# Order of the second router, the shared expert's first tiles and VectorE's shared products

### What does this kernel compute?

```python
def L1_ffn(x, Wr, rb, W1, W2, W3, Ws1, Ws2, Ws3):        # x: the normalised residual stream
    logits = jnp.einsum('bsd,de->bse', x, Wr) * SCALE
    _, idx = jax.lax.top_k(logits + rb, 2)
    w = softmax(jnp.take_along_axis(logits, idx, axis=-1))
    w_full = jnp.sum(one_hot(idx, 8) * w[..., None], axis=-2)
    h = jnp.einsum('bsd,edh->bseh', x, W1) * silu(jnp.einsum('bsd,edh->bseh', x, W3))
    out = jnp.einsum('bsed,bse->bsd', jnp.einsum('bseh,ehd->bsed', h, W2), w_full)
    hs = (x @ Ws1) * silu(x @ Ws3)                        # the shared expert
    return out + hs @ Ws2

x = L0_attn_x                                             # (16, 256, 128)
xn = layernorm(x)
x = x + L0_attn(xn) * silu(L0_ffn(xn))                    # softmax attention, top-1 of 8 experts
xn = layernorm(x)
x = x + L1_attn(xn) * silu(L1_ffn(xn))                    # rotated attention with decay, top-2 of 8 experts
```

### What does the change do?

On TensorE the products `up(0)` and `up(1)`, which stood among the last turns and router products, are issued behind the last router product. `rank` is issued behind `down(1)`, before behind `down(2)`. On VectorE `mult_up(0)` stands behind the first `one_hot`, `mult_up(1)` behind the second, and each later one a stage on: eight of them (0 to 7) stand ahead of the first positions, before ten (0 to 9); 8 follows the first positions, 9 the second, and 10 the last small step. No instruction is added or removed.

```diff
--- before.py
+++ after.py
@@ -238,13 +238,13 @@
                 router(pe, g - 1)
             if g < NG - 2:
                 keep_warm(pe)
-            else:
-                up(pe, g - NG + 2)
         router(pe, NG - 1)
+        up(pe, 0)
+        up(pe, 1)
         for i in own:
-            if i == 3:
+            down(pe, i)
+            if i == 1:
                 rank(pe)
-            down(pe, i)
             if i + 2 in own:
                 up(pe, i + 2)
             if i + 2 == SHARED0 - 1:
@@ -395,15 +395,14 @@
                                  in1=R.rb[:].unsqueeze(1).to_broadcast(per_tile), op0=ALU.mult, op1=ALU.add
                                  ).then_inc(s["sel_ok"], 1)
         dve.wait_ge(s["sel_ok"], 1)
+        one_hot(R.pick[0], sel[:])
         mult_up(0)
-        one_hot(R.pick[0], sel[:])
-        mult_up(1)
         step(dve.scalar_tensor_tensor(out=sel[:], in0=R.pick[0][:], scalar=-BIG, in1=sel[:],
                                       op0=ALU.mult, op1=ALU.add))
         one_hot(R.pick[1], sel[:])
+        mult_up(1)
         dve.tensor_tensor(mask_bf[:].rearrange("p e t -> p (e t)").rearrange("p (t e) -> p t e", e=E),
                           R.pick[0][:], R.pick[1][:], ALU.add).then_inc(s["mask_ok"], 1)
-        mult_up(2)
         dve.wait_ge(s["logits_ok"], 1)
         for n in range(2):
             step(dve.tensor_tensor(hit[:], R.logits[:], R.pick[n][:], ALU.mult))
@@ -411,7 +410,7 @@
         step(dve.tensor_tensor(best[:], top_logit[0], top_logit[1], ALU.max))
         for n in range(2):
             dve.tensor_tensor(top_logit[n], top_logit[n], best[:], ALU.subtract).then_inc(s["diff_ok"], 1)
-        mult_up(3)
+        mult_up(2)
         dve.wait_ge(s["ranked"], 1)
         step(dve.tensor_copy(count1[:, 1:E * NT + 1], p_r[:, E * NT:2 * E * NT]))
         step(dve.tensor_tensor_scan(flat(upto[:]), count1[:, 0:E * NT], R.zeros[:], 0.0, ALU.add, ALU.add))
@@ -427,7 +426,7 @@
                                       op0=ALU.add, op1=ALU.subtract))
         step(dve.scalar_tensor_tensor(out=held[:, c], in0=held[:, f], scalar=1.0 - 2 * P, in1=held[:, a],
                                       op0=ALU.add, op1=ALU.subtract))
-        mult_up(4)
+        mult_up(3)
         step(dve.tensor_tensor(over, held.unsqueeze(2).to_broadcast(starts),
                                R.tile_start[:].unsqueeze(1).to_broadcast(starts), ALU.is_gt))
         step(dve.tensor_reduce(tiles, over, X, ALU.add))
@@ -435,7 +434,7 @@
         step(dve.tensor_scalar(kept[:, 1:E + 1], kept[:, 1:E + 1], float(LAST), float(SLOTS), ALU.min, ALU.mult))
         step(dve.tensor_tensor(kept_rows, kept[:, 1:E + 1], kept[:, 0:E], ALU.subtract))
         step(dve.tensor_scalar(rows[:, 0:2 * E], tiles[:, 0:2 * E], float(SLOTS), None, ALU.mult))
-        mult_up(5)
+        mult_up(4)
         step(dve.tensor_tensor(tiles[:, f], held[:, f], middle_rows, ALU.is_gt))
         step(dve.tensor_scalar(half_rows, tiles[:, f], float(P), None, ALU.mult))
         step(dve.tensor_tensor(full_rows, middle_rows, kept_rows, ALU.subtract))
@@ -447,7 +446,7 @@
         step(dve.scalar_tensor_tensor(out=ends[:, 2 * E:3 * E], in0=gap[:, 2:3].to_broadcast([P, E]), scalar=0.0,
                                       in1=ends[:, 2 * E:3 * E], op0=ALU.max, op1=ALU.add))
         step(dve.tensor_tensor(start, ends[:, 0:3 * E], rows, ALU.subtract))
-        mult_up(6)
+        mult_up(5)
         step(dve.tensor_tensor(shift_by[:, 0:2 * E], start[:, E:3 * E], ends[:, 0:2 * E], ALU.subtract))
         step(dve.tensor_tensor(bound[:, 2 * E:3 * E], held[:, f], kept_rows, ALU.subtract))
         step(dve.tensor_tensor(bound[:, E:2 * E], full_rows, bound[:, 2 * E:3 * E], ALU.min))
@@ -459,15 +458,14 @@
         step(dve.tensor_tensor(start[:, 0:E], start[:, 0:E], upto[:, :, 0], ALU.subtract))
         of_bound = bound.rearrange("p (n e) -> p n e", n=3)
         step(dve.tensor_tensor(of_bound, of_bound, upto[:, :, 0].unsqueeze(1).to_broadcast([P, 3, E]), ALU.add))
-        mult_up(7)
+        mult_up(6)
         step(dve.tensor_tensor(slot[:], p_r[:, 0:E * NT].rearrange("p (e t) -> p e t", e=E), upto[:], ALU.add))
         step(dve.tensor_tensor(beyond, slot[:].unsqueeze(1).to_broadcast(kinds), by_kind(bound), ALU.is_ge))
         step(dve.tensor_tensor(beyond, beyond, by_kind(shift_by), ALU.mult))
-        mult_up(8)
+        mult_up(7)
         step(dve.tensor_tensor(slot[:], slot[:], start[:, 0:E].unsqueeze(2).to_broadcast([P, E, NT]), ALU.add))
         for n in range(3):
             step(dve.tensor_tensor(slot[:], slot[:], beyond[:, n, :, :], ALU.add))
-        mult_up(9)
         dve.wait_ge(s["exps"], 2)
         step(dve.tensor_tensor(best[:], R.weight[0][:], R.weight[1][:], ALU.add))
         step(dve.reciprocal(best[:], best[:]))
@@ -479,9 +477,9 @@
             step(dve.tensor_reduce(pos_f[:], hit[:], X, ALU.add))
             dve.tensor_copy(R.pos[n][:], pos_f[:]).then_inc(s["placed"], 1)
             dve.wait_ge(s["placed"], n + 1)
-            if n == 0:
-                mult_up(10)
+            mult_up(8 + n)
         dve.tensor_scalar(ends[:, 3 * E:4 * E], kept[:, 1:E + 1], float(LAST_AT), None, ALU.add).then_inc(s["own_steps"], 1)
+        mult_up(SHARED0 - 2)
         m.rotate(dve, 0)
         mult_up(SHARED0 - 1)
         m.add_across(dve, 0)
```

### What does the profiler show before the change?

The page is one execution under the profiler, slowest core; times in us unless marked ns, Lnnn a source line. Parts: engine busy times, 40 slices in busy tenths (PEclk is TensorE's granted clock), DMA queues, the critical chain, the costliest instruction groups (busy, mean ns, idle before and its releaser), DMA issues.

```text
span 635.7 us, 15166 instructions
## 1 busy us (share of the span) xinstructions
PE 582.5 (92%) x4724; PEld 475.1 (75%) x4724; DVE 463.7 (73%) x1915; ACT 380.6 (60%) x925; POOL 420.9 (66%) x480
## 2 busy tenths in 40 slices
PE   7999899889999999899999948999799799999996
PEld 4766576667777777677988846887699799999982
DVE  6499999987777777663788868478999444444477
ACT  6667667768878888776433439444688633333332
POOL 8487456647888888882587768003777777777750
PEclk8989989989999999999999977899999899999999
DMA  8647443434455455453777851000114658899476
GB/s 257 178 132 233 137 137 118 135 111 139 152 151 180 158 172 167 147 174 96 226 233 232 246 180 57 0 1 20 56 52 150 218 168 244 252 273 275 150 228 211
DMA packets 68000, 102.45 MB, mean 161 GB/s; under 512 B 9329, under 2 KB 45809, under 8 KB 67921
## 3 DMA queue, kind: packets, MB, share of 16 engines
q1 hardware_dynamic: 58016, 76.68, 41.7%
q0 software_dynamic: 7168, 16.40, 7.2%
q10 hardware_dynamic: 2736, 8.41, 3.4%
HBM read 68.27 MB, written 33.18 MB: 160 GB/s over the span
## 4 chain that ended last, share of the span: by engine, by line
PE 45%; DVE 19%; POOL 16%; DMA 9%; issue 8%; ACT 2%; SPq 1%; DVEq 0%; POOLq 0%
PE a_p_s L1832 8%; POOL slots L1748 7%; DMA a_stacks<-parts 3%; DVE a_high L1149 3%; POOL tok L1559 3%; PE a_p_misc L1844 3%; PE a_p_s L799 2%; DMA parts<-a_part 2%; PE a_p_t L1832 2%; PE a_p_o L827 2%; PE a_p_qk L1844 2%; PE a_p_t L812 2%; PE a_p_s L890 2%; PE a_p_t L905 2%; DVE a_low L1149 2%
## 5 line engine op out<-in xcount | busy, mean ns | idle before, releaser
L1748 POOL DMA_INDIRECT slots<-k_xn,k_pos x64 | 67.2, 1050 | 58.7 <-DVE k_pos L480 39.6
L1149 DVE CUSTOM_DVE_ANT_0 a_high<-a_p_s,f_shared 128x256 f32<-128x256 f32 x168 | 70.8, 421 | 23.4 <-PE a_p_s L800 22.6
L1057 ACT ACTIVATE a_prob_more<-a_p_t 128x384 f32<-128x384 f32 x128 | 63.1, 495 | 34.5 <-PE a_p_t L814 32.8
L1516 POOL TENSOR_TENSOR a_high<-a_high,a_top 128x768 f32<-128x768 f32 x42 | 62.2, 1482 | 32.5 <-DVE a_top L1149 32.0
L799 PE MATMUL a_p_s<-a_stacks 72*128 72x256 bf16 x256 | 71.5, 280 | 11.6 <-DMA a_stacks<-parts 5.7
L2067 DVE TENSOR_TENSOR a_e_ws<-a_p_s,a_e_ws 128x512 f32<-128x512 f32 (+1 forms) x39 | 25.1, 643 | 53.3 <-ACT a_e_ws L1977 52.8
L1559 POOL DMA_INDIRECT tok<-a_fill,a_e_ids x39 | 39.3, 1009 | 30.6 <-DVE a_fill L1449 19.7
L800 PE MATMUL a_p_s<-a_stacks 72*128 72x128 bf16 x256 | 56.3, 220 | 0.0
L1516 POOL TENSOR_TENSOR f_cos_sin<-f_cos_sin,a_top 128x768 f32<-128x768 f32 x22 | 32.5, 1476 | 33.1 <-DVE a_top L1149 32.8
L1832 PE MATMUL a_p_s<-a_fill,a_stacks 128*128 128x256 f32 (+1 forms) x236 | 54.2, 366 | 0.0
L799 PEld LDWEIGHTS a_p_s<-a_stacks 72*128 72x128 bf16 x256 | 25.2, 99 | 35.0 <-DVE a_top L1149 20.4
(11 more groups left out here) (384 smaller groups left out, 1845.5 us busy)
## 6 DMA issues: line engine op xcount, KB each, us to landing
a_stacks<-parts SPq DMA_DIRECT2D x64, 288.0 KB
a_stacks<-in_W SPq DMA_DIRECT2D x39, 384.0 KB, 4.1
a_e_ws<-in_W SPq DMA_DIRECT2D x23, 514.0 KB
slots<-a_fill ACTq DMA_DIRECT2D x19, 432.0 KB, 2.5
parts<-a_part SPq DMA_DIRECT2D x32, 192.0 KB, 2.4
a_stacks<-slots SPq DMA_DIRECT2D x29, 144.0 KB, 4.0
a_fill<-slots SPq DMA_DIRECT2D x19, 144.0 KB, 2.3
k_x<-in_x SPq DMA_DIRECT2D x8, 256.0 KB, 4.2
```

Of the source, the lines that this page charges most:

```text
L1057: act.activation(prob[m % 2][x], p_t[n % 2][:, 0:S + P], ACT.Exp, scale=-1.0).then_inc(s["prob_ok"], 1)
L1149: dve.tensor_tensor_reduce(out=out[:, x, :], in0=p_s[n % banks][:, cols], in1=bias_q[:, h, at], scale=-1.0, scalar=3.0e38, op0=ALU.add, op ...
L1516: pool.tensor_tensor(arg[:, 0:subtracted, :], arg[:, 0:subtracted, :], top[r][:, t, 0:subtracted].unsqueeze(2).to_broadcast([P, subtracted ...
L1748: pool.indirect_dma_start(D["slots1"], bass.IndirectOffsetOnAxis(ap=R.pos[n][:, t:t + 1], axis=0), R.xn[:, t, :], None).then_inc(done, 16)
```

### How fast was the old version?

| what | value |
|---|---|
| time, median of 3 runs | 633.36 us (631.99 to 633.87) |
| the profiled execution: its time, its span | 637.48 us, 635.7 us |
| granted TensorE clock, mean | 0.969 of full speed |
| TensorE busy | 582.5 us (92%) |
| VectorE busy | 463.7 us (73%) |
| ScalarE busy | 380.6 us (60%) |
| GpSimd busy | 420.9 us (66%) |
| chain that ended last | TensorE 45%, VectorE 19%, GpSimd 16%, DMA 9%, issue 8% |
| on that chain, GpSimd's scatters into the slots (L1748) | 7% of the span |

### What did the forecast say?

The bound was the chain from router through positions and scatters to the experts' load, until the attention's end takes over. 2.99 us idle less about 0.4 plus about 0.6, stated as about 3.1, gave 630.3 us, range 628.4 to 632.5.

### What happened to the run time?

The edit saved 0.72% of the run time.

| | before | after |
|---|---|---|
| median time, 14 runs each, side by side | 635.35 us (630.85 to 638.22) | 630.63 us (628.33 to 631.49) |
| ratio, 95% interval | 1 | 0.9928 (0.9905 to 0.9952) |
| profiled execution: time, span | 637.48 us, 635.7 us | 630.89 us, 629.1 us |
| granted TensorE clock, mean | 0.969 | 0.98 |

The change made the kernel faster by 0.7%, between 3 and 6 us. The median of before, 633.36 us when three runs were there, is 635.35 us over the fourteen of the comparison. The kernel before was timed again beside the experiments: 636.1 us beside the first four, 634.98 us beside the last two. Every ratio is of the fast runs of both kernels together (one of 32 runs of the kernel before and one of the twelve with the late load were slow and are left out), so it need not be the quotient of the two medians.

What follows compares the result with a forecast made beforehand.

Steps and rivals of the forecast that it cites:

- VectorE on the logits 3.6 us sooner: Router's end: two shared tiles, about 1.8 us each, leave TensorE's way, so VectorE begins some 3.6 us sooner than 406.45 us.
- Positions 5.8 us sooner: VectorE's first positions, ready at 436.9 us: 3.6 + 1.4 + 1.2 = 6.2 us sooner, less some 0.4 for ScalarE's Silu.
- The scatters' landing moves by as much as the positions: GpSimd's scatters ahead of the experts' load: landing at 501.8 us moves with the positions and no longer holds TensorE.
- TensorE's idle time of 2.99 us goes: TensorE between attention and experts' first tile: 2.99 us gained, less about 0.4 us of last attention pieces waiting for VectorE.
- The attention ends about 0.6 us sooner: Attention's start on TensorE: about 0.6 us gained; 1.2 us wait for the first shared product replaced by one for the ninth.
- the rest of the kernel, bound by TensorE, should shift whole: Everything behind the experts' first tile: moves by the whole gain, about 3.1 us.
- The other side that the prediction named: Ninth and later shared products stall TensorE 3 us or more before the attention: 634.5 us; no chance of its own given.

Runs made afterwards that it cites:

- the first four: Kernel before with TensorE's order alone, VectorE's order alone, or twelve products behind the load wait; changed kernel with late load: 635.28, 641.14, 637.35, 635.26 us.
- the last two: Kernel before with twelve products filling the idle time, 635.01 us; changed kernel with shared products 8 and 9 back ahead of the positions, 630.6 us.

### Why was the prediction right on the direction, and where its sum fell short?

The prediction was 630.3 us with a gain of about 3.1 us (its terms, 2.99 less 0.4 plus 0.6, give 3.2), from slot positions that are ready 5.8 us sooner. The kernel took 630.63 us, but against a median of 635.35 us: the gain was 4.7 us. That the forecast time is so close owes 2 us to the median of before, which stood at 633.36 us when it was made.

All places in a trace are counted from a point that the change leaves alone, the start of ScalarE's last group of normalisations (L262). The first expert turn is TensorE's transpose of the experts' first tile, which needs the load; the first `down` is the first product back to 128 features behind it.

**Main cause.** After the change the expert slots' first positions come sooner (31.57 us behind the common point, before 37.86), GpSimd's scatters follow, the load of the experts' first tile begins 4.7 us sooner (98.27 us, before 102.99), and TensorE no longer idles 2.99 us for that load. Shown by one run: with the changed order kept and only the load made to wait for four more scatters, TensorE idled 3.43 us again, stood within 0.2 us of the kernel before from its first expert turn to the late shared tiles, and the kernel's ratio to before was 0.9983 (0.9953 to 1.0014) in place of 0.9928 (0.9905 to 0.9952).

- *VectorE on the logits 3.6 us sooner, since two shared tiles leave TensorE's way to the last router products.* Right: 7.60 us behind the common point before, 4.19 after, 3.4 us.
- *Positions 5.8 us sooner: those 3.6 us, 1.4 for the wait on the rank counts, 1.2 for two shared products fewer, less 0.4 for new waits.* Right, 6.3 us. The 1.39 us wait for the counts is gone; the 0.4 us of new waits didn't come (0.60 us for ScalarE's Silu, where 0.78 us stood before).
- *The scatters' landing moves by as much as the positions.* Too much: the last scatter that the load needs went out 6.1 us sooner, but it took 5.59 us until the load could begin, before 4.26, so the load came 4.7 us sooner. It cost nothing in this trace, where TensorE no longer waited for the load.
- *TensorE's idle time of 2.99 us goes, but for about 0.4 in which the last attention pieces wait for VectorE.* The size is right, the reason isn't: 0.43 us are left, in a wait for ScalarE. The last pieces do wait 0.40 us for VectorE, but they do so in the kernel before as well, so this is no term of the difference.
- *The attention ends about 0.6 us sooner, one wait of 1.2 us traded for one as long.* Mis-sized: 1.27 us sooner. The new wait is 1.70 us. What the sum left out is TensorE's clock behind the old 1.24 us wait: it was granted at 0.50 from 410 to 412 us. From the start of the first shared `down`, three groups of products took 5.29 us to the start of the next `up`; in a kernel of the old order where the clock stayed full there, the same took 3.88 us.

```profile
407.66 1.16 PE L225 MATMUL a_p_misc<-f_w_sh,a_va 128*128 128x128 f32 x8 [1.24 <-DVE a_va L388]
408.65 3.19 PE L214 MATMUL a_p_s<-k_xt,f_w_sh 128*128 128x256 f32 x8
411.64 1.47 PE L225 MATMUL a_p_qk<-f_w_sh,a_va 128*128 128x128 f32 x8
412.95 1.03 PE L214 MATMUL a_p_s<-k_xt,f_w_sh 128*128 128x256 f32 x4
```

  The idle times that TensorE's rows show from the common point to the attention's end add up to 7.33 us before and 7.79 after. With the 1.4 us of clock before, that accounts for 0.95 of the 1.27 us; the other 0.3 were not taken apart. In the old order a full clock alone brought the attention's end only 0.3 us forward, counted from VectorE's start on the logits, since TensorE then waited 0.88 us for the third shared product:

```profile
413.26 1.13 PE L225 MATMUL a_p_misc<-f_w_sh,a_va 128*128 128x128 f32 x8 [0.88 <-DVE a_va L388]
```

- *Behind the first tile "the rest of the kernel, bound by TensorE, should shift whole".* From the first `down` on it did (5.18 us there, 5.19 us 100 us later), but not ahead of it, and here the sum lacked a term. The first turn came 3.83 us sooner, the first `down` 5.18 us. The 1.35 us between them come from products that ran at half clock behind the idle time, in the kernel before:

```profile
502.00:504.00 2.00, 0.00 (x0) 0.00 (x0) 0.15 (x1) 0.00 (x0) 1.70 (x2) 1.00 0.62 165
504.00:506.00 2.00, 1.93 (x12) 1.93 (x13) 0.00 (x0) 0.38 (x1) 1.39 (x3) 0.67 0.87 265
506.00:508.00 2.00, 2.00 (x7) 1.64 (x6) 0.00 (x0) 1.98 (x4) 1.55 (x2) 0.50 0.57 198
```

These are stretches of 2 us: bounds, length, busy time of TensorE, its weight loads, VectorE, ScalarE and GpSimd, and third from the end the granted clock. TensorE did nothing from 502 to 504 us, and from 506 to 508 the clock was granted at 0.50, 1.2 of 2.4 GHz. After the change it's 1.00 in all stretches from 500 to 510 us. The full price of the slow products is nearer 1.7 us (8.05 against 6.35 below); the changed kernel gives about 0.35 of it back between the turn and the `down`, which take 6.70 us there. The Trainium skill's page "TensorE: Matmul & The Clock Gate", section "Part 1: The HAM clock gate", states these two levels, half rate for an engine that has been idle; the rows agree with 0.50 and 1.00. A run tells the clock from the mere filling of the pipeline: with the old order and twelve products whose results nothing reads in the idle time, the load came no sooner, the first tile's eight products took 1.89 us in place of 2.83, and the first `down` followed the first turn after 6.35 us in place of 8.05. In three kernels that idled 3 us there (before; TensorE's order alone; the changed kernel with the late load) it took 8.04 or 8.05 us, in four that didn't 6.35 to 6.71. In one more, where the twelve products ran behind the idle time, it took 6.33. The timed ratio of the run with the filled idle time, 1.0002 (0.998 to 1.0024), doesn't confirm the 1.4 us of its trace, so this term is shown in the traces and not in the time.

So the sum from the traces is 1.27 (the attention ends sooner), 2.56 (idle time gone) and 1.35 (clock, less what the changed kernel gives back), 5.18 us; the timed difference is 4.7 us, between 3 and 6.

The other side that the prediction named, a stall of TensorE for the shared products behind the positions, did come, but with 1.70 us and not the 3 that it would have taken. Holding those products back is the part of the change that shows no gain: with VectorE's products of shared tiles 8 and 9 put back ahead of the positions, these came 2.5 us later, the attention ended 1.9 us sooner, the first expert turn stood 1.6 us sooner, and the timed ratio was the same (0.9926, 0.99 to 0.9952). In that trace the load began 0.7 us sooner although the positions were later, since its last scatter took 2.56 us to land in place of 5.59.

Nor do the two orders pay alone. With TensorE's order alone VectorE waited 2.10, 1.93 and 1.42 us for shared tiles that it asked for too soon, the positions came when they had in the kernel before, and the ratio was 0.9997 (0.9974 to 1.002). With VectorE's order alone TensorE waited 3.52 us for the first product, and the kernel was slower, 1.0086 (1.0055 to 1.0117).

### What carries over to other kernels?

When an engine idles at the meeting of two chains (here a load and the attention), the gain of shortening the longer one ends where the other takes over: write down both ends, and after the change look again which is last. An idle time of TensorE is worth more than its length where the row behind it runs at half clock, so compare the mean time of the products right behind a wait with that of the same products elsewhere. It is worth less where another engine is just behind: then the faster products only end in the next wait. Two engines that pass tiles to each other must be reordered together: moving one alone turned the whole gain into waits, or worse.

### What was not expected of the hardware?

- A wait of TensorE of about 3 us was followed by half clock in each of the four traces that have one in front of the first expert tile; in the three whose products there are the kernel's own it cost 1.35 to 1.7 us beyond the wait itself.
- Shorter waits are no sure guide. With TensorE's order alone a wait of 1.92 us was followed by half clock (four products in 1.88 us that take 1.04). Behind the same 1.24 us wait for the first shared product the eight products took 3.19 us in the kernel before and 1.89 us in the kernel with the filled idle time; behind the 1.70 us wait of the changed kernel the clock stayed at 1.00.
- The first layer, equal in all these kernels, reached the common point between 396.0 us (TensorE's order alone) and 401.5 us (VectorE's order alone). That spread is larger than the effect, and only a point common to all traces let 1 us be read.
- The time from the start of the last scatter that the load needs to the start of the load was 4.26 us before, 5.59 us in the changed kernel and 2.56 us with ten products ahead. That spread of 3 us lies on the way to the load, and no run here says what sets it.
